# A graph network on one core: the edge sums of layer 0 taken from feature-major attributes, the mask spread by its load, zero fills of 1 MB in three regions

## The chip, the core and the metric

The kernel runs on one core of a Trainium2 chip. The core has TensorE (PE, with its weight loads PEld), VectorE (DVE), ScalarE (ACT), GpSimd (POOL) and SyncE (SP), and 16 DMA engines that serve the transfers issued by SP, ACT and POOL. The metric is the time of one execution in microseconds (us) on the device; lower is better.

## The reference

There are 50000 nodes and 25000 edges with 128 features each. The edges are sorted by `dst`, and `dst` is drawn as 50000 u^2, so that low node numbers have more edges.

```python
# layer 0
sums = segment_sum(edge_attr, dst, num_segments=num_nodes)
counts = segment_sum(ones, dst, num_segments=num_nodes)
agg = sums / maximum(counts, 1.0)[:, None]
h = relu(concatenate([x, agg], axis=-1) @ W1 + b1)
x = layernorm(x + h @ W2 + b2)
# layer 1: attention over edges, eight heads of 16
q, k, v = split(x @ qkv_w.T + qkv_b, 3, axis=1)
scores = (q[tgt] * k[src]).reshape(-1, H, hd).sum(-1) * hd ** -0.5
ex = exp(scores - segment_max(scores, tgt)[tgt])
w = ex / segment_sum(ex, tgt)[tgt]
x = layernorm(x + segment_sum(v[src] * w, tgt) @ out_w.T + out_b)
```

## The kernel before, in words

The work is cut into groups of 512: 49 groups of edges (`EG`) and 98 groups of nodes (`NG`). Three stages follow one another.

**Edge sums** (49 groups). The sum over the edges of one node is a running sum along the edge axis that starts again where `dst` changes. It is one scan over a tile with features on partitions and 512 edges in the free direction (L742): `state = same * state + attr`, where `same` is 1 when an edge has the node of the edge before it. The attributes come from memory with edges on partitions, so PE first turns them round, four transposes of 128x128 into a bank (L969). The mask `same` comes as one row on one partition (`mask_load`, L285); PE spreads it over 128 partitions by a matmul with a row of ones (L972), and ACT copies it from the bank into `same_sb` (L513). DVE scans. PE turns the sums back (L980), and DVE (two tiles, L748) and ACT (two tiles, L519) multiply each row by one over its count and write `rows`. POOL then scatters the 512 rows of the group into `table_d` with four indirect transfers (L410); rows that are not the last of their node are skipped. SP loads attributes and masks four groups ahead (L268, L285); both wait for `a_T`, PE's transposes of the group four before.

**Zero fills.** Nodes without edges need zeros in `table_d`, so ACT's queue writes all its 25.6 MB beforehand: 49 fills of 512 KB (`zero_fill`, L491). Thirteen go out before ACT's first group. From there on there are three in every four groups, each waiting for the fill that used its semaphore before, and `zeroed` counts how far the fills are done. POOL waits for it before it scatters, and SP before it loads a group of the table.

**Nodes** (98 groups, six lags). SP loads `xn` from `x` (L370) and `an` from the table (L361, `mean_load`), the second after waiting for the scatters that it needs. PE transposes both (L999), multiplies by W1 in six passes (L1013) and by W2 (L1024); ACT and DVE do the splits, the relu and two layer norms; SP stores the result. PE starts this stage only after all of `a_mean` (L985, L986). POOL's gathers for layer 1 run beside it as soon as the rows are stored.

**Layer 1** (49 groups of edges) begins when all rows are stored.

Each engine has a queue that is written out in program order: the `steps` helper writes the first groups out, puts the middle ones into a loop, and writes the last ones out. What an engine waits for is named by semaphores in the code. On SP the order ahead of the node stage is: the loads of all edge groups, the bias, four groups of `layer1_loads` (`src_idx` and `reset_sb`, L333 and L336), then `mean_load(0)`.

Of the kernel before, what the change touches and what calls it, by code (L numbers as in the profile page):

```python
# [29 lines left out]
ZROWS = -(-NODES // (EG * P))  # L44
ZSTEP = P * ZROWS
ZFILLS = 3
ZFIRST = EG - 1 - EG // 4 * ZFILLS
# [6 lines left out]
def build(nc, x, attr, dst_tile, next_tile, src_tile, dst_row, prev_row, first_dst, last_dst, w1, b1, w2, b2, qkv_wT, qkv_b, out_wT,  # L54
# [9 lines left out]
    with ctx:  # L64
# [24 lines left out]
        zeros = sb("zeros", [P, 4 * P])  # L89
# [8 lines left out]
        needs = sb("needs", [P, 3])  # L98
        needs_i = sb("needs_i", [1, 3 * P], I32)
        need_scattered = needs_i[:, 0:NG]  # L100
        need_stored = needs_i[:, P:P + EG]
        need_zeroed = needs_i[:, 2 * P:2 * P + EG]
# [7 lines left out]
        attr_sb = sb("attr_sb", [P, 4, TILES, P])  # L110
# [4 lines left out]
        attr_tail = sb("attr_tail", [P, TILES, P])  # L115
# [22 lines left out]
        def lend(tensor, n, cols, dt=F32, parts=P):  # L138
# [16 lines left out]
        zbase_i, zbase_f, zbase_c = lend(o2, 7, EG, I32, EG), lend(o2, 8, EG, parts=EG), lend(o2, 9, EG, parts=EG)  # L155
# [3 lines left out]
        same_sb = an[:, 3, :, :].rearrange("p j f -> p (j f)").bitcast(BF16).rearrange("p (a e) -> p a e", e=GROUP)  # L159
# [4 lines left out]
        xs = attr_sb  # L164
# [8 lines left out]
        mx = sb("mx", [P, 4, GROUP + 1])  # L173
        rden = sb("rden", [P, TILES, HEADS])
        z3, o3 = xn, an
        xd = sb("xd", [P, 2, GROUP])
        same_row = xd[0:1, :, :].rearrange("p a e -> p (a e)").bitcast(BF16).rearrange("p (a e) -> p a e", e=GROUP)
# [8 lines left out]
        names = """weights_in ident_in bias_row_in zero_first rows_in tiles_in attr_tail_in zeroed bias_out bias_in masks_out rcount_out rcount_in  # L186
            consts_set zeros_set iota_done gate_sp gate_dve setup_v setup_t setup_c gate
            a_T a_same a_scan a_back a_mean a_mean_act
# [5 lines left out]
        zero_out = [sem(f"zero_out{k}") for k in range(ZFILLS)]  # L194
# [47 lines left out]
        def node_zeros(g, k):  # L242

            per = ZSTEP // GROUP
            assert ZSTEP % GROUP == 0 and 4 % per == 0
            return g // per + 1 if isinstance(g, int) else (g - k) // per + k // per + 1
# [13 lines left out]
        def _(sp):  # L260
# [21 lines left out]
            def mask_load(g, k):  # L282
                wait(sp, s["a_T"], g - 3)
# [9 lines left out]

            sp.wait_ge(s["zeros_set"], 2)
            full = (EDGES - (EG - 1) * GROUP) // P
            rest = EDGES - (EG - 1) * GROUP - full * P
            tail = attr[(EG - 1) * GROUP:, :]
            sp.dma_start(attr_tail[:, 0:full, :], tail[0:full * P, :].rearrange("(j p) f -> p j f", p=P))\
                .then_inc(s["attr_tail_in"], 16)
            sp.dma_start(attr_tail[0:rest, full, :], tail[full * P:full * P + rest, :])\  # L300
                .then_inc(s["attr_tail_in"], 16)
# [13 lines left out]
            def edge_load(g, k, _=None):  # L315
                if not isinstance(g, int) or 4 <= g < EG - 1:
                    attr_load(g, k)
                if not isinstance(g, int) or 4 <= g < EG:
                    mask_load(g, k)
# [26 lines left out]
            for g in range(4):  # L346
# [776 lines left out]
```

## Time and profile before

| | us |
|---|---|
| median of 3 runs | 1322.15 |
| lowest and highest run | 1320.78, 1326.81 |
| span of the profiled execution | 1316.5 |
| setup and first fills, until ACT's first group | 0 to 31.3 |
| edge sums, from there to PE's first node transpose | 31.3 to 140.1 |
| node stage, to PE's first transpose of layer 1 | 140.1 to 743.3 |
| layer 1, to the end | 743.3 to 1316.5 |

The profiled execution has no time of its own beside its span; its span is 5.65 us below the median of the runs. The stages are read by who starts what first: the first row of a line in the order of time begins a stage.

### The profile page before, as it was taken

What the parts mean: (1) busy time and instruction counts of PE and PEld (TensorE: products, weight loads), DVE (VectorE), ACT (ScalarE), POOL (GpSimd) and SP (SyncE); (2) the same over time, 40 slices, a digit from 0 to 9 for tenths busy, and PEclk for the clock granted to TensorE, in tenths of its full rate; (3) what the DMA queues carried; (4) which work ended last, traced back from release to release, by engine and by line L of the source; (5) the groups of instructions that cost most, each with busy time, mean ns of one, the idle gap of its engine ahead of it and who ended that gap; (6) DMA issues with size and microseconds to landing.
All of it is one profiled execution on the core that took longest, in us unless ns stands there. A gap on an engine that the chain in (4) does not pass through costs nothing. (4 is left out here: it accounts for less than half of the span.)

```text
span 1316.5 us, 26379 instructions
## 1 busy us (share of the span) xinstructions
PE 1081.6 (82%) x5888; PEld 788.1 (60%) x5888; DVE 1081.2 (82%) x3658; ACT 917.1 (70%) x2055; POOL 818.0 (62%) x792
## 2 busy tenths in 40 slices
PE   1787899999999999999999188877777777777762
PEld 0555688888888888888888145544444444444442
DVE  3888488998989898898989379999888878887882
ACT  0555478898988889898889455676646665666582
POOL 0677777777777741221212664777777777777776
PEclk9888899999999999999999598999989998999885
DMA  7999567767777776665655321112111212222111
GB/s 264 342 328 330 179 180 219 223 213 230 221 230 230 229 216 184 196 190 186 197 184 176 110 51 43 36 45 46 50 52 51 56 53 55 55 56 56 49 41 36
DMA packets 145073, 193.89 MB, mean 147 GB/s; under 512 B 36459, under 2 KB 70744, under 8 KB 145018
## 3 DMA queue, kind: packets, MB, share of 16 engines
q1 hardware_dynamic: 105998, 123.63, 30.7%
q0 software_dynamic: 25088, 43.70, 12.0%
q10 hardware_dynamic: 13932, 26.02, 5.6%
q14 instruction: 43, 0.35, 0.1%
q8 instruction: 12, 0.20, 0.1%
HBM read 97.82 MB, written 102.96 MB: 153 GB/s over the span
## 5 line engine op out<-in xcount | busy, mean ns | idle before, releaser
L417 POOL DMA_INDIRECT rows<-table_scratch,gather_i x196 | 197.2, 1006 | 250.2 <-SPq L386 192.6
L417 POOL DMA_INDIRECT attr_sb<-table_scratch,src_idx x196 | 209.3, 1068 | 78.7 <-issue 74.7
L410 POOL DMA_INDIRECT out<-an,out_idx x196 | 216.3, 1104 | 64.7 <-issue 61.3
L410 POOL DMA_INDIRECT table_scratch<-rows,scatter_i x196 | 194.4, 992 | 97.1 <-issue 50.6
L1024 PE MATMUL bank<-w_sb,hT 128*128 128x128 f32 x1568 | 201.1, 281 | 0.0
L1024 PEld LDWEIGHTS bank<-w_sb,hT 128*128 128x128 f32 x1568 | 182.4, 191 | 22.2 <-issue 22.2
L550 ACT ACTIVATE o<-o,nb,rs 128x128 f32<-128x128 f32 x392 | 160.8, 487 | 0.0
L601 ACT ACTIVATE xT<-bank 128x512 f32<-128x512 f32 x49 | 29.3, 597 | 164.5 <-PE bank L1046 164.5
L565 ACT ACTIVATE hT<-bank,b_sb 128x512 f32<-128x512 f32 x196 | 122.4, 676 | 5.4 <-PE bank L1013 5.4
L557 ACT ACTIVATE x<-x,nb,rs 128x128 f32<-128x128 f32 x294 | 123.0, 486 | 2.6 <-DVE nb L779 2.6
L534 ACT ACTIVATE x_hi<-bank 128x512 fp32r<-128x512 f32 x98 | 58.6, 598 | 69.0 <-PE bank L999 69.0
L1043 PE MATMUL bank<-ident,attr_sb 128*128 128x128 f32 x196 | 32.9, 293 | 84.0 <-DMA attr_sb<-table_scratch,src_idx 84.0
L1043 PEld LDWEIGHTS bank<-ident,attr_sb 128*128 128x128 f32 x196 | 23.0, 146 | 119.8 <-DMA attr_sb<-table_scratch,src_idx 91.6
L1013 PE MATMUL bank<-x_hi,w_hi 128*128 128x512 f32 x196 | 85.1, 434 | 0.0
L794 DVE BATCH_NORM_STATS2 st<-x 128x6 f32<-128x128 f32 x392 | 84.7, 278 | 0.0
L813 DVE BATCH_NORM_STATS2 st<-o 128x6 f32<-128x128 f32 x392 | 82.2, 272 | 0.3
L593 ACT ACTIVATE an<-xn,nb,rs 128x128 f32<-128x128 f32 x196 | 80.2, 489 | 0.4 <-DVE nb L873 0.4
L894 DVE TENSOR_TENSOR xn<-bank,rows 128x512 f32<-128x512 f32 x49 | 33.9, 691 | 55.5 <-PE bank L1073 55.5
L1013 PE MATMUL bank<-a_hi,w_hi 128*128 128x512 f32 x196 | 77.1, 393 | 0.0
L1013 PE MATMUL bank<-x_hi,w_lo 128*128 128x512 f32 x196 | 76.9, 392 | 0.0
L742 DVE TENSOR_TENSOR_SCAN sumT<-an,sumT,bank 128x512 f32<-128x512 bf16 x48 | 61.3, 1277 | 18.5 <-ACT an L513 16.9
L776 DVE TENSOR_TENSOR x_lo<-bank,x_hi 128x512 fp32r<-128x512 f32 x98 | 67.6, 690 | 10.8 <-ACT x_hi L534 10.7
(157 smaller groups left out, 2868.2 us busy)
## 6 DMA issues: line engine op xcount, KB each, us to landing
table_scratch<-zeros ACTq DMA_DIRECT2D x49, 512.0 KB, 6.8
an<-table_scratch SPq DMA_DIRECT2D x98, 256.0 KB
xn<-x SPq DMA_DIRECT2D x98, 256.0 KB
table_scratch<-x SPq DMA_DIRECT2D x98, 256.0 KB
out<-o SPq DMA_DIRECT2D x98, 256.0 KB
attr_sb<-attr SPq DMA_DIRECT2D x48, 256.0 KB
reset_sb<-reset_scratch SPq DMA_DIRECT2D x49, 128.0 KB, 3.0
table_scratch<-rows,scatter_i POOLq DMA_INDIRECT x196
```

Source lines behind the costliest of these rows:

```text
L410: pool.indirect_dma_start(out=target, out_offset=bass.IndirectOffsetOnAxis(ap=index[:, j:j + 1], axis=0), in_=source(j), in_offset=None, b ...
L417: pool.indirect_dma_start(out=target(j), out_offset=None, in_=source, in_offset=bass.IndirectOffsetOnAxis(ap=index[:, j:j + 1], axis=0), b ...
L550: i = nc.scalar.activation(o2[:, m, j, :], o2[:, m, j, :], ACT.Identity, bias=nb2[:, m, j:j + 1], scale=rs2[:, m, j:j + 1])
L557: i = nc.scalar.activation(x1[:, m, j, :], x1[:, m, j, :], ACT.Identity, bias=nb1[:, m, j:j + 1], scale=rs1[:, m, j:j + 1])
L565: i = nc.scalar.activation(hT[:, m % 2, c, :], banks[2 + 2 * (m % 2) + c][:, :], ACT.Relu, bias=b1_sb[:, c:c + 1])
L593: i = nc.scalar.activation(o3[:, m, j, :], z3[:, m, j, :], ACT.Identity, bias=nb3[:, m, j:j + 1], scale=rs3[:, m, j:j + 1])
L742: V.tensor_tensor_scan(sumT[:, k, :], same_sb[:, k % 2, :], banks[k % 2][:, :], start, ALU.mult, ALU.add).then_inc(s["a_scan"], 1)
L776: V.tensor_tensor(x_lo[:, k % 2, :], banks[0][:, :], x_hi[:, k % 2, :], ALU.subtract)
L794: i = V.bn_stats(st1[:, kz % 2, j, :], x1[:, kz, j, :])
L813: i = V.bn_stats(st2[:, kr % 2, j, :], o2[:, kr, j, :])
L1013: i = T.matmul(bank[:, :], left, right[:, m % 2, :], start=(n == 0), stop=(n == 5))
L1024: i = T.matmul(bank[:, j * P:(j + 1) * P], hT[:, m % 2, c, j * P:(j + 1) * P], w2_sb[:, c, :], start=False, stop=(c == 1 and j == TILES - 1))
```

## The change

What it does, part by part:

- The host hands over the attributes with features on partitions, group by group (`attrT`, padded to 49 full groups). A group is loaded as 128 rows of 2 KB. The transposes L969, `attr_tail` and its two loads are gone.
- `same_sb` is loaded by SP for all 128 partitions from the one row in memory, 128 packets of 1 KB a group. The matmul L972 and the copy L513 are gone; DVE scans straight from the two loaded tiles.
- All four tiles of a group are scaled by ACT; DVE's two are gone. The copies of `rcount_t` move from DVE to ACT.
- Loads of attributes and masks wait for `a_scan`, DVE's scan of the group four before.
- The fills are 24 of 1 MB (8 KB a partition, from `zeros`, now a part of `mx`) and a tail of 848 rows. Ten go out at the start, five more one by one ahead of every eighth group, the last ten together after ACT's group 40. No fill waits for another. Three semaphores count three regions of the table (fills 0 and 1, 2 to 9, 10 to 24); POOL waits for region 0 and by register for the others, with two register loads a group in place of one; SP waits by region.
- The split of the biases moves from DVE to POOL. The four `layer1_loads` move from before `mean_load(0)` to SP's node group 12. The start value of `mx` is written after the node stage, behind a wait for all fills.

```diff
+ZREGIONS = (0, 2, 10, ZNUM)
+ZLOOP = 5
...
             def attr_load(g, k):
-                wait(sp, s["a_T"], g - 3)
+                wait(sp, s["a_scan"], g - 3)
                 stand(sp, "gate_sp")
-                sp.dma_start(attr_sb[:, k, :, :],
-                             attr[bass.ds(g * GROUP, GROUP), :].rearrange("(j p) f -> p j f", p=P))\
+                sp.dma_start(attr_sb[:, k, :], attrT[bass.ds(g, 1), :, :].rearrange("g p e -> (g p) e"))\
                     .then_inc(attr_in[k], 16)
...
-                sp.dma_start(same_row[:, k, :], same_d[bass.ds(g * GROUP, GROUP)].unsqueeze(0))\
+                sp.dma_start(same_sb[:, k, :],
+                             same_d[bass.ds(g * GROUP, GROUP)].unsqueeze(0).to_broadcast((P, GROUP)))\
                     .then_inc(same_in[k], 16)
...
-                    pool.wait_ge(s["zeroed"], pool.value_load(need_zeroed[:, g:g + 1], min_val=1, max_val=EG))
+                    pool.wait_ge(zero_out[0], region_zeroed(0))
+                    fills = [pool.value_load(need_zeroed[r - 1][:, g:g + 1], min_val=1, max_val=region_zeroed(r))
+                             for r in (1, 2)]
+                    pool.wait_ge(zero_out[1], fills[0])
+                    stand(pool, "gate")
+                    pool.wait_ge(zero_out[2], fills[1])
...
+            for z in range(ZREGIONS[2]):
+                zero_fill(z)
+            act.wait_ge(s["setup_t"], 5)
...
             def mean_act(g, k, q):
-                if inside(g, EG):
-                    act.wait_ge(s["a_T"], g + 1)
-                    wait(act, s["a_scan"], g - 1)
-                    nc.scalar.activation(same_sb[:, k % 2, :], banks[4 + k % 2][:, :], ACT.Copy)\
-                        .then_inc(s["a_same"], 1)
                 h, m = g - 1, (k - 1) % 4
                 if inside(h, EG):
                     act.wait_ge(s["a_back"], h + 1)
-                    for j in range(TILES // 2, TILES):
+                    for j in range(TILES):
...
+            for part in range(ZLOOP):
+                zero_fill(ZREGIONS[2] + part)
+                for g in range(part * 8 + 1, part * 8 + 9):
+                    mean_act(g, g % 4, g // 4)
+            for z in range(ZREGIONS[2] + ZLOOP, ZNUM):
+                zero_fill(z)
+            for g in range(ZLOOP * 8 + 1, EG + 1):
+                mean_act(g, g % 4, g // 4)
...
             def sums(g, k, _=None):
+                dve.wait_ge(same_in[k], slot_count(g, k, 16))
+                dve.wait_ge(attr_in[k], slot_count(g, k, 16))
+                wait(dve, s["a_back"], g - 3)
+                wait(dve, s["a_scan"], g)
+                start = 0.0 if isinstance(g, int) and g == 0 else sumT[:, (k - 1) % 4, GROUP - 1:GROUP]
+                V.tensor_tensor_scan(sumT[:, k, :], same_sb[:, k, :], attr_sb[:, k, :], start,
+                                     ALU.mult, ALU.add).then_inc(s["a_scan"], 1)
```

On ACT's queue the first fills and groups stood like this before; `table_scratch` is `table_d`, `an` is the copy of the mask and `rows` are the scaled sums.

```order
L491 DMA table_scratch<-zeros 256x1x512 x13
L513 ACT_TABLE_LOAD
L513 ACTIVATE an<-bank 128x512
L491 DMA table_scratch<-zeros 256x1x512
L513 ACTIVATE an<-bank 128x512
L519 ACTIVATE rows<-bank,rcount_t 128x128 x2
```

After the change the same place, and the end of the edge sums, read as follows on ACT's queue.

```order
L491 DMA table_scratch<-mx 128x2048 x10
L502 ACT_TABLE_LOAD
L502 ACTIVATE rcount_t<-bank 128x98 x2
L491 DMA table_scratch<-mx 128x2048
L511 ACTIVATE rows<-bank,rcount_t 128x128 x32
...
L491 DMA table_scratch<-mx 128x2048 x9
L494 DMA table_scratch<-mx 848x1x128
L511 ACTIVATE rows<-bank,rcount_t 128x128 x36
L529 ACTIVATE x_hi<-bank 128x512
```

The fills moved from between all groups to the front, to every eighth group and to one block of ten ahead of the last nine groups; the mask's copy is gone and the scaled rows have doubled.

On SP's queue the passage from the edge loads to the node loads stood like this before; `xd` holds the mask's row.

```order
L285 DMA xd<-same_scratch 1x512
L323 DMA bias<-bias_scratch 3x256
L333 DMA src_idx<-src_i 128x4
L336 DMA reset_sb<-reset_scratch 128x512
...
L352 TENSOR_LOAD needs_i
L352 ISA x2
L361 DMA an<-table_scratch 128x512
L370 DMA xn<-x 128x512
```

After the change the same passage on SP's queue has these rows.

```order
L255 DMA attr_sb<-attrT 128x512
L271 DMA xd<-same_scratch 128x512
L300 DMA bias<-bias_scratch 3x256
L326 TENSOR_LOAD needs_i
L326 ISA x2
L339 DMA an<-table_scratch 128x512
L351 DMA xn<-x 128x512
```

The eight loads for layer 1 have left this place, the last group's attributes have come to it, and the mask's load is now 128 partitions wide.

## Rows read from the trace of the kernel before

**Rows 1.** The page: busy time, and the span in 40 slices.

```profile
span 1316.5 us, 26379 instructions
PE 1081.6 (82%) x5888; PEld 788.1 (60%) x5888; DVE 1081.2 (82%) x3658; ACT 917.1 (70%) x2055; POOL 818.0 (62%) x792
...
PE   1787899999999999999999188877777777777762
...
DMA  7999567767777776665655321112111212222111
```

**Rows 2.** Stretches: start:end, length, busy us of each engine, PEclk, DMA share, GB/s.

```profile
0.00:4.00 4.00, 0.00 (x0) 0.00 (x0) 1.44 (x8) 0.00 (x0) 0.86 (x8) 1.00 0.48 119
24.00:28.00 4.00, 0.00 (x0) 0.00 (x0) 0.00 (x0) 0.00 (x0) 0.00 (x0) 1.00 1.07 404
31.00:136.00 105.00, 81.81 (x427) 56.38 (x427) 84.25 (x143) 59.37 (x146) 73.98 (x76) 0.85 1.03 334
600.00:650.00 50.00, 50.00 (x310) 41.30 (x309) 44.92 (x208) 45.06 (x114) 7.97 (x8) 1.00 0.59 184
```

**Rows 3.** Order of time: start, us, engine, line, [idle before <-releaser].

```profile
0.91 0.48 DVE L670 MEMSET zeros<- 128x512 f32 x1 [0.91 <-PEq L1116]
3.82 0.26 DVE L681 CAST hT<-hT 128x196 f32<-128x196 int32 x1 [1.59 <-DMA hT<-prev_row]
20.66 3.28 ACTq L491 DMA_DIRECT2D table_scratch<-zeros  x2
28.73 1.19 SPq L268 DMA_DIRECT2D attr_sb<-attr  x1
31.32 1.28 ACT L513 ACT_TABLE_LOAD   x1 [31.32 <-issue]
41.78 0.54 ACTq L491 DMA_DIRECT2D table_scratch<-zeros  x1
127.40 0.97 POOL L410 DMA_INDIRECT table_scratch<-rows,scatter_i  x1 [0.30 <-issue]
127.95 0.49 SPq L333 DMA_DIRECT2D src_idx<-src_i  x1
134.44 0.65 SPq L370 DMA_DIRECT2D xn<-x  x1
140.16 1.09 PE L999 MATMUL bank<-ident,xn 128*128 128x128 f32 x4 [2.87 <-DMA xn<-x]
...
743.35 1.09 PE L1043 MATMUL bank<-ident,attr_sb 128*128 128x128 f32 x4 [19.15 <-DMA attr_sb<-table_scratch,src_idx]
```

**Rows 4.** The edge sums, 31 to 150 us, grouped by line.

```profile
L742 DVE TENSOR_TENSOR_SCAN sumT<-an,sumT,bank 128x512 f32<-128x512 bf16 x48 | 61.3, 1277 | 18.5 <-ACT an L513 16.9 <-issue 0.7 <-PE bank L980 0.6
L980 PE MATMUL bank<-ident,sumT 128*128 128x128 f32 x196 | 39.5, 335 | 32.1 <-DVE sumT L742 31.3 <-issue 0.3
L519 ACT ACTIVATE rows<-bank,rcount_t 128x128 f32 (+1 forms) x98 | 30.6, 364 | 26.8 <-PE bank L980 26.4
L513 ACT ACTIVATE an<-bank 128x512 bf16<-128x512 f32 x49 | 29.1, 597 | 19.8 <-PE bank L972 8.4 <-DVE sumT L742 6.8 <-issue 4.1
L748 DVE TENSOR_SCALAR rows<-bank,rcount_t 128x128 f32 (+1 forms) x98 | 28.7, 334 | 0.3 <-PE bank L980 0.3
```

**Rows 5.** The scan's own answer: durations, first and last start.

```profile
L742 DVE TENSOR_TENSOR_SCAN sumT<-an,sumT,bank x48: 1269/1280/1281, 34.6 to 135.3; 128x512 f32<-128x512 bf16 x48
```

**Rows 6.** POOL's scatters, their own answer: durations, first and last start.

```profile
L410 POOL DMA_INDIRECT table_scratch<-rows,scatter_i x196: 967/972/1378, 39.2 to 292.0; - x196
```

**Rows 7.** DMA queues from 2 to 136 us: packets, MB, share of the 16 engines.

```profile
DMA packets 45717, 43.03 MB, mean 321 GB/s; under 512 B 4466, under 2 KB 32513, under 8 KB 45711
q10 hardware_dynamic: 13863, 25.89, 54.6%
q1 hardware_dynamic: 29498, 14.74, 38.0%
q0 software_dynamic: 2350, 2.35, 5.5%
```

**Rows 8.** DMA queues from 136.5 to 139.5 us, where q1 loads rows of 2 KB.

```profile
q1 hardware_dynamic: 490, 0.87, 78.1%
```

**Rows 9.** DMA queues from 900 to 1100 us, and the mask load there.

```profile
q1 hardware_dynamic: 7776, 2.44, 5.9%
...
reset_sb<-reset_scratch SPq DMA_DIRECT2D x19, 128.0 KB, 3.0
```

**Rows 10.** DMA queues from 300 to 600 us.

```profile
q1 hardware_dynamic: 29376, 53.49, 54.5%
```

**Rows 11.** DMA queues from 31 to 136 us: q10 carries the fills.

```profile
q10 hardware_dynamic: 10634, 20.48, 55.4%
q1 hardware_dynamic: 24692, 12.20, 40.1%
```

More of the change, by code:

```diff
@@ L173, in build @@
         mx = sb("mx", [P, 4, GROUP + 1])
+        zeros = mx[:, :, :].rearrange("p a e -> p (a e)")[:, 0:ZROWS * P]
         rden = sb("rden", [P, TILES, HEADS])
@@ L193, in build @@
         attr_in = [sem(f"attr_in{k}") for k in range(4)]
-        zero_out = [sem(f"zero_out{k}") for k in range(ZFILLS)]
+        zero_out = [sem(f"zero_out{k}") for k in range(len(ZREGIONS) - 1)]
         dst_in = [sem(f"dst_in{k}") for k in range(4)]
@@ L240, in node_rows, with region_zeroed, last_fill @@
             return t[bass.ds(node_base(g), GROUP), :].rearrange("(p j) f -> p j f", j=TILES)
[L242 to L246, printed above, removed]
+        def region_zeroed(r):
+            return 16 * (ZREGIONS[r + 1] - ZREGIONS[r]) + (1 if r else 0)
+        def last_fill(rows):
+            return min(-(-rows // ZSTEP), ZNUM)
         def stand(eng, gate):
@@ L344, in layer1_loads @@
                         .then_inc(out_idx_in[m], 16)
-            for g in range(4):
-                layer1_loads(g, g)
             sp.wait_ge(s["needs_made"], 1)
@@ L356, in mean_load @@
                 stand(sp, "gate_sp")
-                sp.wait_ge(s["zeroed"], node_zeros(g, k))
-                if isinstance(g, int) and g == 3:
-                    sp.wait_ge(s["a_scan"], EG)
+                if isinstance(g, int):
+                    for r in range(len(zero_out)):
+                        if last_fill(node_base(g) + GROUP) > ZREGIONS[r]:
+                            sp.wait_ge(zero_out[r], region_zeroed(r))
+                else:
+                    for r in range(len(zero_out)):
+                        sp.wait_ge(zero_out[r], region_zeroed(r))
                 stand(sp, "gate_sp")
@@ L365, in node_io @@
             def node_io(g, k, _=None):
+                if isinstance(g, int) and g == 12:
+                    for q in range(4):
+                        layer1_loads(q, q)
                 if inside(g, NG):
@@ L515, in mean_act @@
+            for z in range(ZREGIONS[2]):
+                zero_fill(z)
+            act.wait_ge(s["setup_t"], 5)
+            for b in range(2):
+                nc.scalar.activation(rcount_t[:, b * (ET // 2):(b + 1) * (ET // 2)],
+                                     banks[6][:, b * P:b * P + ET // 2], ACT.Copy).then_inc(s["rcount_set"], 1)
+            act.wait_ge(s["rcount_set"], 2)
+            def mean_act(g, k, q):
                 h, m = g - 1, (k - 1) % 4
@@ L755, in _ @@
+            steps(dve, EG, 0, sums)
             dve.wait_ge(s["weights_in"], 16 * 8)
@@ L829, in _ @@
             steps(dve, NG, 6, node_dve)
+            for r in range(len(zero_out)):
+                dve.wait_ge(zero_out[r], region_zeroed(r))
+            V.memset(mx[:, 0, 0:1], -FAR).then_inc(s["e_carry"], 1)
+            dve.wait_ge(s["e_carry"], 1)
             def edge_dve(g, k, q):
@@ L951, in _ @@
             pe.wait_ge(s["setup_v"], 29)
-            for c in range(3):
+            for c in range(4):
                 i = T.transpose(banks[7][0:1, c * P:(c + 1) * P], needs[:, c:c + 1], ident[:, :])
@@ L958, in _ @@
                     .then_inc(s["setup_t"], 1)
-            pe.wait_ge(s["attr_tail_in"], 32)
             def edge_sums(g, k, _=None):
-                if inside(g, EG):
-                    last = isinstance(g, int) and g == EG - 1
-                    if not last:
-                        pe.wait_ge(attr_in[k], slot_count(g, k, 16))
-                    wait(pe, s["a_scan"], g - 1)
-                    for j in range(TILES):
-                        src = attr_tail[:, j, :] if last else attr_sb[:, k, j, :]
-                        T.transpose(banks[k % 2][:, j * P:(j + 1) * P], src, ident[:, :])
-                    pe.wait_ge(same_in[k], slot_count(g, k, 16))
-                    T.matmul(banks[4 + k % 2][:, :], ones3[0:1, :], same_row[:, k, :], start=True, stop=True)\
-                        .then_inc(s["a_T"], 1)
                 h, m = g - 1, (k - 1) % 4
```

153 lines of the change are left out of this document (53 added, 100 removed).

## The prediction

> **What bounds the kernel now.** I read the page first [rows 1]. PE is at 9 from slice 5 to slice 21, falls to 1, and stays at 7 to 8. Outside the first four or five slices nothing in this diff removes work. In the node stage PE is busy 50.00 of 50.00 us at full clock [rows 2], so that stage takes as long as it takes from the moment it starts. The stages behind it begin when it has stored its rows. The whole kernel therefore moves with one moment, PE's first transpose of nodes at 140.16 us [rows 3], and the question is where that moment goes.
>
> Ahead of it are the edge sums. DVE's scans run from 34.6 to 135.3, 48 of them, so a group takes (135.3 - 34.6)/47 = 2.14 us [rows 5]. The scan itself is 1.28; DVE's scaling adds 28.7/49 = 0.59, and the scan sits idle for 18.5 us, 16.9 of it for ACT's copy of the mask [rows 4]. So a group is a round trip: PE, ACT, DVE and back. The same stretch is also full for the DMA engines: share 1.03 at 334 GB/s [rows 2]. Both limits are near each other, and the diff takes one away and leaves the other.
>
> **What the change takes from the engines.** Per group DVE keeps one scan, 1.28 us plus about 0.05 between scans: 1.33. ACT loses the mask's copy (0.60) and gets four tiles where two took 30.6/49 = 0.62; I take 1.14 to 1.24 for four. PE keeps 39.5/49 = 0.81 [rows 4]. All lie beside one another, so the engines alone could do a group in 1.33 us in place of 2.14. The first load that has to wait for its turn, group 4, was issued at 28.73 behind the weights [rows 3]. I leave it there, land it at 33, and 45 scans at 1.33 then end at 93. With 4 us to PE's first node transpose the engine floor is 97.
>
> **What the DMA engines have to carry.** I count DMA time as the share of the 16 engines times the stretch. The 134 us from 2 to 136 hold 43.03 MB [rows 7]. The fills' queue took 0.546 x 134 = 73.2 us for 25.89 MB, 2.83 us per MB. SP's queue, mostly 512 B packets, took 50.9 us for 14.74 MB, 3.45 per MB. The 19 scatter groups of POOL in it took 0.055 x 134 = 7.4 us, 0.39 a group. Of the new work:
> - Fills. 15 of the 25 stand ahead of ACT's group 40: 15.73 MB and 0.2 of other loads, at 2.83 gives 45 us. I assume that rows of 8 KB cost per MB what rows of 2 KB do; no row shows an 8 KB row of a fill.
> - Attributes, 49 x 0.262 = 12.85 MB in packets of 2 KB. Bounds: 0.781 x 3 / 0.87 = 2.69 us per MB [rows 8] and 0.545 x 300 / 53.49 = 3.06 [rows 10]. I take 2.83: 36.4 us (34.6 to 39.3). It was 12.6 MB at 3.45, 43.4 us, so this edit gives 7 back.
> - Masks, 49 x 128 packets of 1 KB, 6.42 MB. They cost almost nothing before (49 packets). The nearest row is the same kind of load in layer 1: 0.059 x 200 = 11.8 us of q1 for 19 of them, 0.62 each, with the index loads in it [rows 9]. The lower end is bytes at 2.83, 0.37 each. I take 0.50: 24.5 us (18 to 30).
> - Weights and setup on SP's queue: 14.74 less 12.6 of attributes and about 1 of tails and loads for later, 1.2 MB, 4 us.
> - Scatters of about 16 groups by then, 6.2 us.
>
> The sum is 116 us of DMA time. The stretch from 31 to 136 shows share 1.03 [rows 2], so 113 us of clock. It begins at 2 us, and about 1 us is lost to the thin start (share 0.48 from 0 to 4). So the last edge loads would land at 116, if nothing of the last ten fills came between. But these go out after ACT's group 40, when some four groups are still to be loaded: 1.6 MB. With equal shares as much of the fills passes beside them, 4.5 us, giving 120. Behind the last load come a scan, the transposes and ACT's four tiles, 1.3 + 0.7 + 1.2 and waits between: 4 us. PE starts on nodes at 124, 16 us before 140.16.
>
> **Gain the diff moves elsewhere.** Before, PE waited 2.87 us for `xn` [rows 3], since SP issued eight loads of layer 1 (one of them at 127.95) before the node loads. Now they come at node group 12. There SP has four groups of lead, 24 us at some 6 us a group (98 between 140 and 743 [rows 3]), to hide 5 us of issuing; were the lead gone they would cost those 5. The longer clearing of `zeros`, 2048 columns at 0.48 us per 512 = 1.9, still ends before DVE's next work at 3.82 [rows 3]. The bias split on POOL, the second register load per group (49 of them) and the wait ahead of `mx` lie beside idle time: POOL's scatters run from 39 to 292 us [rows 6], over 150 us into the node stage without holding it up, and all fills are down long before layer 1. If POOL's cover went, 49 register loads at the 0.30 that POOL idles between transfers [rows 3] would cost 15 us. Copying `rcount_t` on ACT, two small copies, happens while the DMA engines are behind anyway. I cost these at nothing.
>
> **Two rules of the Trainium skill against the trace.** The row shows that the DMA engines moved 404 GB/s for 4 us, fills with 512 B loads beside them [rows 2]. The Trainium skill, DMA: Bandwidth & Descriptors, section Specifications, puts memory at about 358 GB/s for a core. By bytes the work up to the last edge load is 40.0 MB: 15.7 of fills, 12.9, 6.4, 1.4 of setup, 2.0 of scatters and 1.6 of the last fills. That would take 112 us at that figure, and PE would start at 119, an estimate from that page; by the row's 404 it is 99 us and a start at 107. The trace goes above the page here, for a short stretch.
> In the stretch from 31 to 136, SP's queue passed 24692 packets and the fills 10634 [rows 11], so packets were not passed one for one. The same page, section Queues, rings and completion order, says that an engine takes turns between queues packet by packet; that would speak against fills of 8 KB a row beside loads of 1 and 2 KB, and it is the page behind the last rival.
>
> **The rivals.**
> (a) *DMA-bound as summed*: start at 115 to 131, the terms at their inner bounds. Time 1322 - 16 = 1306, range 1297 to 1313. Chance 0.45.
> (b) *The DMA engines carry it faster.* Share 1.07 at 404 GB/s is seen for 4 us. Then 40.0 MB take 99 us and PE starts at 3 + 99 + 4 = 106 or 107, still behind the engine floor of 97. Gain 33: 1289. For it: larger rows. Against it: 334 GB/s as the long mean. Chance 0.22, from 1288 to 1296.
> (c) *The masks eat the gain.* With masks at 0.62, attributes at 3.06 and share 1.00: 45 + 39.3 + 30.4 + 4 + 6.2 = 125, start at 3 + 125 + 4.5 + 4 = 137. Gain 3: 1319 (1313 to 1322). Chance 0.13.
> (d) *ACT is held at the block of ten fills; no gain.* Where a queue is full, a fill of 512 KB takes about 1.6 us to issue, against 0.54 when it isn't [rows 3]: 3.3 us per MB. If the limit counts bytes, 8.4 of the last 9.9 MB are issued at that rate, 28 us, from ACT's group 40 at about 102 on. Nine groups of 1.2 follow: 141. Time 1323, the change doing nothing. If it counts rows, 8 a DMA engine for a fill in place of 16, most of it goes out at once, which I think likelier. Chance 0.10.
> (e) *Slower: the last ten fills go ahead of the last groups.* Place: the DMA engines, at the loads of groups 44 to 48. If all 9.9 MB pass first, 28 us stand where I put 4.5: start at 148, 1330. It is slower by over 0.5% from a start at 146.8 on, that is when more than 22 of the 28 us, 7.9 MB, pass first. Against it: only loads of four groups are left to be delayed, and packets of SP's queue outnumbered the fills' [rows 11]. Chance 0.10.
>
> **Numbers.** The median of runs is 1322.15, and the sum is made on the profiled execution, whose span is 5.65 us shorter; I take the moved start off the median: 1322.15 - 16 = 1306. 0.5%, 6.6 us, is about what a measurement of this kernel tells from no change. Faster: all of (a) and (b) and 0.03 of (c), 0.70. Within: the rest of (c) and (d), 0.20. Slower: (e), 0.10. The range goes from (b) to the end of (c), 1289 to 1321, which leaves out (d) and (e); (a) alone has 1297 to 1313.
>
> **What would show it.** Right: PE's first node transpose near 124, the DMA share at 1.0 from 4 to 120 us, scans that wait for the loads of `attr_sb` or the mask and not for an engine, about 1.7 us from scan to scan; the node stage still some 600 us long, PE at 50 of 50. (b) shows as over 370 GB/s over the stretch, (c) as q1 above 65 us of DMA time, (d) as ten issues of fills with 3 us each on ACT's queue, (e) as a hole in the scans after group 44 with the fills' queue full. The prediction is wrong altogether if the node stage gets longer by what it starts earlier, for instance through loads of `an` held up by scatters or by fills that are still under way.

## The result, and the profile after

The changed kernel takes 1332.65 us (median of 4 runs, 1327.71 to 1335.12) against 1322.37 for the kernel before beside it: ratio 1.0075, interval [1.0052, 1.0099]. It is slower by 0.75%; 1306 was predicted, and the time lies outside the range. The profiled execution took 1327.71, the lowest of the four, with a span of 1325.9.

The page of the changed kernel: busy times, PE in 40 slices, DMA share, and the costliest row of the edge sums.

```profile
span 1325.9 us, 25602 instructions
...
PE 1051.9 (79%) x5644; PEld 769.0 (58%) x5644; DVE 1056.9 (80%) x3551; ACT 916.2 (69%) x2106; POOL 834.7 (63%) x796
...
PE   0553599999999999999999188788767777787662
...
DMA  9899656666777776655555321121112222222111
...
L719 DVE TENSOR_TENSOR_SCAN sumT<-xd,sumT,attr_sb 128x512 f32<-128x512 bf16 x48 | 61.7, 1284 | 57.7 <-DMA xd<-same_scratch 56.8
```

The engines lost the work that the diff takes from them: PE 29.7 us, DVE 24.3 [rows 1]. The scan now stands idle for 57.7 us, and 56.8 of it end with the landing of a mask; before, it was 18.5 us, mostly for ACT [rows 4].

Stretches of the changed kernel (start:end, length, busy us of each engine, PEclk, DMA share, GB/s): the even middle of the edge sums, their end, and the node stage.

```profile
46.00:106.00 60.00, 35.65 (x128) 22.89 (x128) 42.39 (x33) 36.16 (x128) 47.50 (x42) 1.00 0.88 299
108.00:142.00 34.00, 8.23 (x31) 5.18 (x29) 9.21 (x8) 9.27 (x34) 26.49 (x25) 1.00 1.02 395
600.00:650.00 50.00, 50.00 (x322) 42.15 (x321) 45.30 (x216) 44.70 (x110) 8.52 (x9) 1.00 0.61 195
```

The same kernel in order of time (start, us, engine, line, [idle before <-releaser]), at the three places where something changed. L491 and L494 are fills, L255 and L271 the loads of attributes and mask, L719 is the scan, L511 ACT's scaling of rows. The third line shows the last five of the seven fills that ACT issues in one go from 109.46 on.

```profile
3.79 7.98 ACTq L491 DMA_DIRECT2D table_scratch<-mx  x10
...
35.67 0.47 SPq L255 DMA_DIRECT2D attr_sb<-attrT  x1
...
112.26 6.09 ACTq L491 DMA_DIRECT2D table_scratch<-mx  x5
...
118.39 1.31 ACTq L494 DMA_DIRECT2D table_scratch<-mx  x1
...
119.75 2.18 ACT L511 ACTIVATE rows<-bank,rcount_t 128x128 f32<-128x128 f32 x8 [10.00 <-issue]
...
121.47 1.28 DVE L719 TENSOR_TENSOR_SCAN sumT<-xd,sumT,attr_sb 128x512 f32<-128x512 bf16 x1 [6.46 <-DMA xd<-same_scratch]
...
134.62 1.28 DVE L719 TENSOR_TENSOR_SCAN sumT<-xd,sumT,attr_sb 128x512 f32<-128x512 bf16 x1 [5.27 <-DMA xd<-same_scratch]
...
141.77 1.28 DVE L719 TENSOR_TENSOR_SCAN sumT<-xd,sumT,attr_sb 128x512 f32<-128x512 bf16 x1 [5.86 <-DMA xd<-same_scratch]
...
147.39 1.11 PE L956 MATMUL bank<-ident,xn 128*128 128x128 f32 x4 [1.23 <-ACT rows L511]
...
208.30 0.60 SPq L310 DMA_DIRECT2D src_idx<-src_i  x1
...
214.31 0.36 SPq L351 DMA_DIRECT2D xn<-x  x1
...
217.87 0.66 PE L956 MATMUL bank<-ident,xn 128*128 128x128 f32 x4 [2.07 <-DMA xn<-x]
...
752.31 1.09 PE L1000 MATMUL bank<-ident,attr_sb 128*128 128x128 f32 x4 [18.67 <-DMA attr_sb<-table_scratch,src_idx]
```

Read it from the back. Layer 1 begins at 752.31 instead of 743.35 [rows 3], 8.96 us later, which is the whole difference of the spans (9.4) but 0.4. PE's first node transpose comes at 147.39 instead of 140.16: 7.23 of the 8.96. The rest lies in the node stage, where the transposes at 217.87 wait 2.07 for `xn`.

These are the starts of some scans, which is the quickest way to see where the edge sums lost what they had won:

| scan | 0 | 4 | 24 | 40 | 44 | 45 | 46 | 47 | 48 | first node transpose |
|---|---|---|---|---|---|---|---|---|---|---|
| before | 33.2 | 41.4 | 83.0 | 118.2 | 126.5 | 129.0 | 130.7 | 133.4 | 135.3 | 140.2 |
| after | 24.4 | 41.5 | 78.5 | 108.2 | 121.5 | 128.1 | 134.6 | 141.8 | 143.7 | 147.4 |

At scan 40 the changed kernel is 10 us ahead; at scan 45 it is 0.9 us ahead, and from scan 46 on it is behind. Scans 44 to 47 stand 6.6 to 7.2 us apart, and in this time ten fills are under way.

DMA queues of the changed kernel from 112 to 128 us (packets, MB, share of the 16 engines; q10 carries the fills, q1 SP's loads).

```profile
DMA packets 1673, 6.69 MB, mean 418 GB/s; under 512 B 292, under 2 KB 576, under 8 KB 1013
...
q10 hardware_dynamic: 739, 5.40, 80.3%
q1 hardware_dynamic: 642, 0.91, 15.3%
```

With both queues full, SP's gets 642 packets through in 16 us beside 739 of the fills, 40 a microsecond. A group has 128 of attributes and 128 of the mask: 6.4 us. That is what stands between the scans. The first 2 us of this stretch had only 18 of SP's packets; from 114 to 128 us it is 624 beside 632.

The block also holds ACT, which issues its ten fills from 108.61 to 119.70 and stands idle for 10.00 us. Here that is hidden: ACT has caught up at 125.7 and then waits 4.84 us for PE, which waits for scan 45, which waits for its mask.

### The profile page after: what moved, and what is told of

Read it like the earlier page. It is cut to its first block and busy times, and to the rows that moved or that the text cites. A ratio compares the mean times of both kernels' runs of the same rounds, so it can differ in the third digit from the quotient of the medians.

```text
span 1325.9 us, 25602 instructions
## 1 busy us (share of the span) xinstructions
PE 1051.9 (79%) x5644; PEld 769.0 (58%) x5644; DVE 1056.9 (80%) x3551; ACT 916.2 (69%) x2106; POOL 834.7 (63%) x796
## 5 line engine op out<-in xcount | busy, mean ns | idle before, releaser
L392 POOL DMA_INDIRECT table_scratch<-rows,scatter_i x196 | 206.5, 1053 | 92.5 <-issue 52.9
L981 PEld LDWEIGHTS bank<-w_sb,hT 128*128 128x128 f32 x1568 | 182.4, 191 | 22.2 <-issue 22.2
L552 ACT ACTIVATE x<-x,nb,rs 128x128 f32<-128x128 f32 x294 | 123.0, 486 | 2.6 <-DVE nb L748 2.6
L719 DVE TENSOR_TENSOR_SCAN sumT<-xd,sumT,attr_sb 128x512 f32<-128x512 bf16 x48 | 61.7, 1284 | 57.7 <-DMA xd<-same_scratch 56.8
L939 PE MATMUL bank<-ident,sumT 128*128 128x128 f32 x196 | 54.0, 433 | 54.5 <-DVE sumT L719 45.2
L511 ACT ACTIVATE rows<-bank,rcount_t 128x128 f32<-128x128 f32 x196 | 55.6, 370 | 53.5 <-PE bank L939 43.4
L939 PEld LDWEIGHTS bank<-ident,sumT 128*128 128x128 f32 x196 | 35.3, 217 | 73.0 <-DVE sumT L719 54.3
```

The lines of the kernel that those rows point to most:

```text
L392: pool.indirect_dma_start(out=target, out_offset=bass.IndirectOffsetOnAxis(ap=index[:, j:j + 1], axis=0), in_=source(j), in_offset=None, b ...
L552: i = nc.scalar.activation(x1[:, m, j, :], x1[:, m, j, :], ACT.Identity, bias=nb1[:, m, j:j + 1], scale=rs1[:, m, j:j + 1])
L719: V.tensor_tensor_scan(sumT[:, k, :], same_sb[:, k, :], attr_sb[:, k, :], start, ALU.mult, ALU.add).then_inc(s["a_scan"], 1)
L939: i = T.transpose(banks[2 + m % 2][:, j * P:(j + 1) * P], sumT[:, m, j * P:(j + 1) * P], ident[:, :])
L981: i = T.matmul(bank[:, j * P:(j + 1) * P], hT[:, m % 2, c, j * P:(j + 1) * P], w2_sb[:, c, :], start=False, stop=(c == 1 and j == TILES - 1))
```

## The experiments

Each ratio is to the kernel before, run beside it. The stage times of all runs come first, each from one profiled execution, since the arguments use them side by side. "Start" is PE's first node transpose, "layer 1" its first transpose there.

| kernel | ratio [interval] | scan 40 | 44 | 48 | start | layer 1 | nodes take |
|---|---|---|---|---|---|---|---|
| before | 1 | 118.2 | 126.5 | 135.3 | 140.2 | 743.3 | 603.2 |
| after | 1.0075 [1.0052, 1.0099] | 108.2 | 121.5 | 143.7 | 147.4 | 752.3 | 604.9 |
| late10 | 1.0066 [1.0043, 1.0089] | 107.3 | 114.2 | 120.5 | 124.2 | 749.8 | 625.6 |
| rows2k | 1.0093 [1.0065, 1.0121] | 104.6 | 113.9 | 142.6 | 148.1 | 756.6 | 608.6 |
| masks4 | 0.9951 [0.9925, 0.9977] | 98.9 | 107.5 | 121.5 | 128.7 | 738.6 | 609.9 |
| spread_l1 | 1.0061 [1.0040, 1.0082] | 107.7 | 121.5 | 144.0 | 147.6 | 751.1 | 603.5 |
| front2 | 1.0128 [1.0085, 1.0172] | 114.5 | 137.5 | 151.3 | 155.0 | 763.7 | 608.7 |
| spread15 | 0.9931 [0.9906, 0.9955] | 108.1 | 114.6 | 121.0 | 124.7 | 734.9 | 610.3 |
| even512 | 1.0021 [1.0006, 1.0037] | 116.4 | 124.6 | 134.5 | 138.2 | 745.1 | 606.9 |
| both | 0.9865 [0.9842, 0.9888] | 99.3 | 106.3 | 112.6 | 116.3 | 724.4 | 608.1 |
| both2 | 0.9855 [0.9831, 0.9878] | 101.3 | 107.9 | 114.5 | 118.2 | 725.1 | 606.8 |
| before_fills | 0.9852 [0.9826, 0.9879] | 101.7 | 108.6 | 115.4 | 119.4 | 726.5 | 607.1 |
| even_masks4 | 0.9898 [0.9868, 0.9928] | 100.2 | 108.2 | 116.1 | 119.7 | 729.6 | 609.9 |

### late10: the block of ten fills behind ACT's last edge group

```diff
+            for g in range(ZLOOP * 8 + 1, EG + 1):
+                mean_act(g, g % 4, g // 4)
             for z in range(ZREGIONS[2] + ZLOOP, ZNUM):
                 zero_fill(z)
-            for g in range(ZLOOP * 8 + 1, EG + 1):
-                mean_act(g, g % 4, g // 4)
```

> The changed kernel with its last ten fills moved behind ACT's last edge group; nothing else differs. Theory P (the block of ten fills stands in the DMA engines beside the last loads, and each packet of 1 or 2 KB waits out one of 8 KB): the scans after group 44 keep the 1.8 us of the groups before in place of about 7, PE's first node transpose comes near 127 instead of 147, and the time falls by some 18 to 20 us, to about 1313. Rival M (the masks' own transfers set the end): the first node transpose moves by under 5 us. A third possibility: the fills now stand beside the first node loads and hold those up by as much as they gave.

The start comes 23.2 us earlier, at 124.2, and the holes between the last scans are gone: from 44 to 48 it takes 6.3 us in place of 22.2. So the block is what delayed them. Yet the kernel stays slower than the one before, 1329.2 us where about 1313 was expected; it is the third possibility. Its order of time, from the first node transposes on:

```profile
123.91 9.87 ACTq L491 DMA_DIRECT2D table_scratch<-mx  x7
124.23 1.12 PE L956 MATMUL bank<-ident,xn 128*128 128x128 f32 x4 [1.23 <-ACT rows L511]
...
137.24 1.09 PE L956 MATMUL bank<-ident,xn 128*128 128x128 f32 x4 [11.05 <-DVE a_lo L752]
...
161.83 1.12 PE L956 MATMUL bank<-ident,xn 128*128 128x128 f32 x4 [6.40 <-DMA xn<-x]
```

The same block now does two other things. ACT issues it from 123.0 to 135.1, and its splits of node group 0 wait behind it: PE stands for 11 us (the releaser named is DVE's `a_lo`, and DVE's splits themselves wait 12.9 us for ACT's `x_hi`). Then the node loads on SP's queue wait among the fills, 6.4 us at 161.83. The nodes take 20.7 us longer than in the changed kernel. The block costs time at either place, by another path at each.

### rows2k: the same fills as rows of 2 KB

```diff
-                    act.dma_start(table_d[base:base + ZSTEP, :].rearrange("(p r) f -> p (r f)", p=P), zeros)\
+                    act.dma_start(table_d[base:base + ZSTEP, :].rearrange("(p a b) f -> p a (b f)", p=P, b=4),
+                                  zeros[:, 0:4 * P].unsqueeze(1).to_broadcast((P, ZROWS // 4, 4 * P)))\
```

> The changed kernel with each 1 MB fill written as four rows of 2 KB a partition, read from 512 of the zero columns; bytes, order and places of all fills are as they were. Theory P: what counts is the length of the packet that stands between two packets of SP's queue. With 2 KB a turn the last loads pass at 3 to 4 us a group instead of 7, the weights sooner too, and PE's first node transpose comes at 130 to 137. Rival B (the block's bytes stand ahead of the loads, whatever their packets): the last groups still take 7 us each and nothing moves.

The loads do get past these fills faster. DMA queues from 12 to 30 us, while ten fills are under way:

```profile
q10 hardware_dynamic: 2871, 5.72, 81.8%
q1 hardware_dynamic: 2038, 1.46, 24.7%
```

From 12 to 18 us SP's queue was partly empty. From 20 to 30 us, with both full, the same query gives:

```profile
q10 hardware_dynamic: 1497, 2.97, 76.5%
q1 hardware_dynamic: 1490, 0.99, 30.6%
```

That is one for one again, 149 packets of SP's a microsecond, where the changed kernel passed 49 from 20 to 34 us (682, beside 722 of the fills). But the start is 148.1, as late as with 8 KB and not the 130 to 137 expected, by another mechanism. In order of time:

```profile
107.06 24.84 ACTq L491 DMA_DIRECT2D table_scratch<-mx  x7
...
139.81 4.05 DVE L720 TENSOR_TENSOR_SCAN sumT<-xd,sumT,attr_sb 128x512 f32<-128x512 bf16 x3 [20.82 <-PE bank L940]
```

ACT is held for 24.84 us by seven fills, 3.5 each, cannot scale rows, and the scan waits 20.8 us for a buffer. This is rival (d), with its 3.3 us per MB. So what holds ACT grows with the number of rows: ten fills of 8 KB rows went out in 8.0 us at the start of the changed kernel, the same bytes in as many fills of 2 KB rows in 27.4. It doesn't vanish with 8 KB rows: seven of these took 8.89 us in the block, where one alone took 0.34.

### masks4: the mask is loaded for the first four groups alone

```diff
                     attr_load(g, k)
-                    mask_load(g, k)
...
-                dve.wait_ge(same_in[k], slot_count(g, k, 16))
+                dve.wait_ge(same_in[k], 16)
```

> The changed kernel with the mask loaded for the first four groups only; later scans use those masks again, so the sums are of other segments, but all other work is the same. It gives the price of 45 mask loads. Theory P: the block of fills still holds up the last attribute loads, whose packets are now half as many, so the last groups take 3 to 4 us each instead of 7; with the groups before at 1.5 instead of 1.8, PE's first node transpose comes near 124. Rival M expects the same sign and no step at group 44 at all: scans 1.33 us apart to the end, first node transpose under 112.

DMA queues from 108 to 124 us:

```profile
q10 hardware_dynamic: 669, 4.88, 74.2%
q1 hardware_dynamic: 665, 1.20, 19.6%
```

One for one again, with almost only 2 KB rows on SP's side: bytes a microsecond went up by a third, packets did not. The last groups, with half the packets, come at about 3.5 us each, as expected, and rival M's scans without a step are ruled out. The start is 18.7 us earlier, at 128.7 where 124 was expected. It is no clean price of a mask: 9.3 of the 18.7 us are won by scan 40, the rest among the ten fills, and PE's first node transpose waits 4.72 us for `xn`, which SP's queue brings.

### spread_l1: layer 1's first loads one pair a node group

```diff
-                if isinstance(g, int) and g == 12:
-                    for q in range(4):
-                        layer1_loads(q, q)
+                if isinstance(g, int) and 10 <= g < 14:
+                    layer1_loads(g - 10, g - 10)
```

> The changed kernel with the four pairs of layer 1 loads given to node groups 10, 11, 12 and 13, one pair each, instead of all at 12. Theory L (SP has under 4 us of lead for the loads of xn, and the block of eight issues takes 6): the step of 2.2 us between PE's node groups 11 and 12 is gone, and nothing else moves; the time falls by 2.2 us, to about 1330.4. Rival: the step comes from the DMA work of the four reset loads and stays, spread over four groups.

In the profile the hole shrinks but isn't gone as expected: from the transposes of node group 11 to those of 12 it takes 6.76 us, with 8.14 in the changed kernel and 5.91 elsewhere. The whole time, 1.0061 against 1.0075, can't tell a microsecond from nothing.

### front2: two fills at the start, the block of nine kept

```diff
-            for z in range(ZREGIONS[2]):
+            for z in range(ZREGIONS[1]):
                 zero_fill(z)
-            for part in range(ZLOOP):
-                zero_fill(ZREGIONS[2] + part)
-                for g in range(part * 8 + 1, part * 8 + 9):
-                    mean_act(g, g % 4, g // 4)
-            for z in range(ZREGIONS[2] + ZLOOP, ZNUM):
+            for g in range(1, ZLOOP * 8 + 1):
+                if g % 3 == 1:
+                    zero_fill(ZREGIONS[1] + g // 3)
+                mean_act(g, g % 4, g // 4)
+            for z in range(ZREGIONS[2] + ZLOOP + 1, ZNUM):
                 zero_fill(z)
```

> The changed kernel with two fills at the start in place of ten; fills 2 to 15 go out one ahead of every third edge group of ACT, and the block ahead of the last nine groups holds nine fills instead of ten. Theory P: the weights and the loads of group 4 no longer take turns with 8 KB packets, so the fifth scan comes near 28 in place of 41.6; the groups then run at about 2.1 us, slower than 1.8 by the fills among them, and the block of nine still holds up the last ones at 7 us each, so PE's first node transpose comes at 138 to 144. Rival B (total bytes set the end, wherever the fills are): the same 147 as before within 2 us.

The slowest of all, and the start of 155.0 is a miss; 138 to 144 was expected. Scan 4 comes at 30.0, 11 us earlier than in the kernel before, but a fill for every third group makes the groups from 24 to 40 take 2.26 us where one for every eighth gave 1.86, at a DMA share of 0.94; scan 40 is 6 us later than in the changed kernel. Then the block does what it did:

```profile
124.54 1.32 DVE L719 TENSOR_TENSOR_SCAN sumT<-xd,sumT,attr_sb 128x512 f32<-128x512 bf16 x1 [4.86 <-DMA xd<-same_scratch]
131.10 1.28 DVE L719 TENSOR_TENSOR_SCAN sumT<-xd,sumT,attr_sb 128x512 f32<-128x512 bf16 x1 [5.25 <-DMA xd<-same_scratch]
137.55 1.28 DVE L719 TENSOR_TENSOR_SCAN sumT<-xd,sumT,attr_sb 128x512 f32<-128x512 bf16 x1 [5.16 <-DMA xd<-same_scratch]
144.04 1.28 DVE L719 TENSOR_TENSOR_SCAN sumT<-xd,sumT,attr_sb 128x512 f32<-128x512 bf16 x1 [5.21 <-DMA xd<-same_scratch]
```

### spread15: the ten fills of the block one each to node groups 0 to 9

```diff
-            for z in range(ZREGIONS[2] + ZLOOP, ZNUM):
-                zero_fill(z)
...
+                if isinstance(g, int) and 15 + g < ZNUM:
+                    zero_fill(15 + g)
```

> The changed kernel with the block of ten fills given to ACT's node groups 0 to 9, one each, and SP's written-out node groups extended by eight so that no load waits for fills that it doesn't need. Theory P with what late10 showed (a block of ten holds ACT for 12 us in issuing and the node loads for longer): the first node transpose comes at 124 as in late10, and with one fill a group the node stage has no hole longer than 1 us but the known 2.2 at group 12; layer 1 begins at 727 to 731 and the time is about 1306, 14 to 16 us under the kernel before. Rival N (the node stage can't start early, since its table loads wait for scatters or its loads for fills anyway): holes of 10 to 20 us in the first ten node groups, and a time of 1320 or more.

Start 124.7, as in late10, and here it is kept: the nodes take 610.3 us, 5.4 more than in the changed kernel in place of 20.7. Layer 1 begins 17.4 us earlier than there, and the ratio is 0.9931. Beside the place of ten fills only SP's written-out node groups differ, eight more of them.

The expected 727 to 731 for layer 1 and 1306 us are missed all the same, by 4 and by 6. PE's node groups 10 and 11 come 9.0 and 8.8 us after the ones before, in place of 5.9. Ahead of group 10 PE waits 2.90 us for `xn`, with the tail fill (L494) issued at 174.17 under way. The second step has no wait for a load: after the wait PE is granted half its clock, the level of 1.2 GHz, for 6 us, and does half the matmuls. The stretches around it:

```profile
183.00:186.00 3.00, 0.10 (x2) 0.07 (x2) 1.63 (x9) 0.34 (x1) 2.39 (x3) 0.87 0.95 324
186.00:192.00 6.00, 6.00 (x19) 5.02 (x20) 3.97 (x18) 4.06 (x11) 4.47 (x6) 0.50 0.74 238
192.00:198.00 6.00, 6.00 (x39) 4.98 (x38) 3.42 (x20) 3.50 (x10) 4.47 (x6) 1.00 0.73 168
```

So a wait of 2.9 us cost some 6 us here.

### even512: no block anywhere, all fills ahead of the nodes

```diff
-ZROWS = 16
+ZROWS = 8
...
-ZREGIONS = (0, 2, 10, ZNUM)
+ZREGIONS = (0, 4, 20, ZNUM)
...
+            for g in range(1, EG + 1):
+                if ZREGIONS[1] + g - 1 < ZNUM:
+                    zero_fill(ZREGIONS[1] + g - 1)
```

> The changed kernel with 49 fills of 512 KB (4 KB a partition), four at the start and then one ahead of every ACT group, all before the node stage, as many bytes in the same stretch as in the kernel before and none in a block. It prices the DMA work of the new loads alone. Theory M2 (before the fills' placement, the sum of DMA time is what limits: 25.6 MB of fills and 19.3 MB of loads): no hole anywhere, about 2.4 us a group, first node transpose at 138 to 146, no gain over the kernel before in spite of 1.33 us of DVE work a group. Theory P alone (only blocks of 8 KB packets hurt): first node transpose under 130.

The middle of the edge sums, and the queues from 2 to 136 us:

```profile
46.00:106.00 60.00, 27.09 (x98) 17.15 (x96) 32.06 (x25) 27.78 (x98) 47.84 (x40) 1.00 1.03 399
```

```profile
DMA packets 27579, 49.50 MB, mean 369 GB/s; under 512 B 4546, under 2 KB 14147, under 8 KB 27572
...
q10 hardware_dynamic: 8373, 25.92, 48.6%
q1 hardware_dynamic: 16961, 21.35, 46.9%
```

Here nothing is uneven, and the start is 138.2: two microseconds ahead of the kernel before, 1.0021 as a whole. With all 26 MB of fills ahead of the nodes the DMA engines are the limit, at share 1.03 for 60 us on end, and SP's queue, with the new attributes and masks, carries 21.35 MB where it carried 14.74 [rows 7]. That is what theory M2 expected. Evenness alone doesn't make the change pay.

### both, both2 and before_fills: fills spread into the node stage, with and without the change

`both` issues two fills at the start, eight one at a time ahead of every fourth edge group, and 15 in node groups 0 to 14, with layer 1's first loads at groups 16, 18, 20 and 22. `both2` gives the 15 to every second node group, and those loads to 33 to 36. `before_fills` is the kernel before, its matmul and copy of the mask and its transposes of the attributes included, with the fills of `both`: their places, their rows of 8 KB in place of 2 KB, and no fill that waits for another.

```diff
-            for z in range(ZREGIONS[2]):
+            for z in range(ZREGIONS[1]):
                 zero_fill(z)
...
+            for g in range(1, ZLOOP * 8 + 1):
+                if g % 4 == 1 and ZREGIONS[1] + g // 4 < ZREGIONS[2]:
+                    zero_fill(ZREGIONS[1] + g // 4)
+                mean_act(g, g % 4, g // 4)
...
+                if isinstance(g, int) and 10 + g < ZNUM:
+                    zero_fill(10 + g)
```

> Both moves at once: two fills at the start, eight ahead of every fourth edge group up to 29, fifteen in ACT's node groups 0 to 14, and the layer 1 loads one pair each at node groups 16, 18, 20 and 22. Theory P: the fifth scan near 28, first node transpose near 105, node stage as long as before (603 us), time about 1287, faster than both kernels. Rival N: the node stage fills the gap with waits and the time stays above 1310.

> As the kernel called both, but the fifteen fills of the node stage go out at every second node group, up to group 28, and the layer 1 loads at groups 33 to 36; SP's and ACT's written-out node groups are longer for it. Theory P: with 1 MB per 12 us instead of per 6 us beside some 220 GB/s of node transfers the holes of both (5 us in groups 8 to 15) go, layer 1 begins near 720 and the time is about 1299. Rival: the scatters behind region 2, now complete only near 290 us, hold up the table loads of the groups past 40, and the time rises over that of both.

> The kernel before with only the fills changed, placed as in both: 1 MB fills, two at the start, eight among the first thirty edge groups, fifteen in the node groups 0 to 14, three regions. Attributes, mask matmul, copies, scaling and the place of the layer 1 loads stay as they were. If the fills' placement is the whole gain and the feature-major loads give nothing, the first node transpose comes at 114 to 118 as in both and the time is 1304. If the round trip of 2.1 us a group over PE, ACT and DVE is what holds it once the fills are out of the way, the scans run from about 20 to 125, the first node transpose comes at 124 to 130 and the time is 1306 to 1312.

All three come out alike: 0.9865, 0.9855 and 0.9852. For `both` that is a miss: it starts at 116.3 and takes 1303.6 us, with 105 and 1287 expected, and between 46 and 106 us its DMA share is 0.94. `both2` (725.1 and 1301.7 us, 720 and 1299 expected) is no faster beyond noise. `before_fills` falls between its two cases in the start and below both in time, 1302.0. The first node transpose of `both`, then rows of `before_fills`: its middle, its scans from 20 to 150 us, and its first node transpose.

```profile
116.27 1.11 PE L955 MATMUL bank<-ident,xn 128*128 128x128 f32 x4 [1.23 <-ACT rows L510]
```

```profile
46.00:106.00 60.00, 49.73 (x288) 33.20 (x288) 54.72 (x96) 38.73 (x96) 45.65 (x48) 0.91 0.80 258
```

```profile
L747 DVE TENSOR_TENSOR_SCAN sumT<-an,sumT,bank 128x512 f32<-128x512 bf16 x48 | 61.4, 1278 | 8.6 <-ACT an L519 8.1
```

```profile
119.41 0.63 PE L1009 MATMUL bank<-ident,xn 128*128 128x128 f32 x4 [2.02 <-issue]
```

The kernel before, with only its fills changed, starts its nodes at 119.4, 20.8 us earlier than it did, and its scans wait for ACT's copy and hardly for anything else. The changed data path, with the same placement, starts at 116.3 and is not faster as a whole. So the gain that the experiments found is that of the fills, and the feature-major attributes with the mask by load are worth nothing that was measured with the fills placed like this. How much of it is the fills' place and how much their longer rows or the waits between them that are gone wasn't run on the kernel before. One reserve: the profiled execution of `before_fills` took 1307.38, 5.3 over its median, with a layer 1 of 579.1 us where the other kernels have 572 to 576; the ratio rests on six runs, the stage times on this one.

### even_masks4: even512 without 45 masks

> The kernel called even512 with masks loaded for the first four groups only (later scans use those again, so the sums are of other segments). It prices 45 mask loads where the DMA engines are full and no fill stands in a block: 5.9 MB. By their bytes at the 399 GB/s of even512 the first node transpose moves from 138 to 123; by 0.5 us each, the term of my sum, to 116; if engines and latency limit instead, it moves by under 5 us.

Edits and omission are those of even512 and masks4 together. The start goes from 138.2 to 119.7, 18.5 us for 45 masks or 0.41 each, between the two prices that were expected. The share is 1.03 and 1.04 from 46 to 106 us in the two kernels and no block stands in either, so this is the clean price, of masks where the DMA engines are full: 128 packets of 1 KB each, 5.9 MB in all, take 18.5 us, where at the 411 GB/s of that stretch their bytes would take 14.3 (an estimate).

## Why the prediction was wrong

**The step that failed.** "With equal shares as much of the fills passes beside them, 4.5 us, giving 120." That sentence shared bytes; the queues shared packets. 642 of SP's packets passed beside 739 of the fills' while nearly each fill packet was 8 KB and SP's were mostly 1 or 2, so 0.91 MB passed beside 5.40. Against the start without the block, 124.2 and 124.7 in late10 and spread15, the block cost 23 us where the sum had 4.5. By the rule of turns between queues in the Trainium skill, DMA: Bandwidth & Descriptors, section Queues, rings and completion order, the trace agrees: 642 to 739, and 624 to 632 from 114 us on. The trace shows these counts, not the order inside one DMA engine.

Rival (e) had the place, the start (148; it was 147.4) and the time (1330). Its sum let all 9.9 MB of the block pass ahead of the last loads, and by turns of one packet that is nearly what came: 9.65 MB of fills from 110 to 143 us. Its threshold was summed wrongly, in favour of "not slower": 116 + x + 4 reaches 146.8 at x = 26.8 of the 28 us, not at 22.

**The reading behind it.** I gave (e) 0.10 because SP's packets outnumbered the fills' by 24692 to 10634 [rows 11]. The numbers were right and the conclusion was not: in the kernel before, from the fourth group on, a fill waits for the fill four groups earlier, so no more than three are out at a time, in rows of 2 KB. Such a ratio tells what was issued, not how the engines choose when both queues are full. A full stretch was in the trace too, 24 to 28 us at 404 GB/s [rows 2], and counting packets by queue there was the look that I didn't take: it gives 334 of SP's beside 685 of the fills', so where the DMA engines were busiest SP's packets did not outnumber the others at all.

**The DMA sum.** Without the block it said 116 + 4 = 120; measured were 124.2 and 124.7. Two terms were off in the kernel's favour: masks cost 0.41 each (even512 to even_masks4), not 0.50, and rows of 8 KB 2.45 us per MB (44.1% of 144 us for 25.88 MB, from 2 to 146), not 2.83. What was missing is idle time: the share was 0.88 from 46 to 106 where I had 1.03. My reading of it, argued and not tested: SP has four groups of buffers, one fill passing in turn with their loads empties them, and until the next load is issued the DMA engines have less to do than they could. The tail of 4 us is right: 143.7 to 147.4 is 3.7.

**The moved loads.** "There SP has four groups of lead, 24 us at some 6 us a group". It hadn't: `xn` for the transposes at 217.87 was issued at 214.31, behind the eight loads of 208.30 to 214.2, and PE waited 2.07 us. SP issues `xn` of a group some 4 us ahead, since it waits for the buffer of the group four before. The price was 2.2 us (8.14 less 5.91), with 5 named as the bound.

**What held.** The engine floor of 1.33 us a group: where the loads are there, scans follow each other that fast (114.24 and 115.56 in late10), and the scans' waits in the changed kernel ended with loads, 56.8 of 57.7 us. The node stage as one block that follows its start: 603.2 and 604.9 us. POOL's register loads, the biases and the copies of `rcount_t` cost nothing that shows in these stage times. Rival (d) was half right: with rows of 8 KB the block held ACT for 11.1 us, not 28, and rows2k showed the long case. In the changed kernel the late masks hide it. Had the loads been in time, nine groups of 1.2 us behind 119.7 would still have put the start at about 132 (an estimate), 8 us behind late10.

**The warning at the end.** The prediction named a node stage that gets longer by what it starts earlier, through fills still under way. late10 is that case: 625.6 us against 603.2. An earlier start alone isn't a gain; 23 us of it shrank to 2.5 at layer 1.

**What stays open.** Whether the kernel before gains by the place of its fills alone, with rows of 2 KB, wasn't run. Whether a short block issued by another engine than ACT would be harmless wasn't run. Layer 1's length varied between 572 and 579 us from profile to profile, for no reason found. And both2 against before_fills, 0.9855 and 0.9852, leaves room for some 4 us in either direction for the data path.

## What to carry to other kernels

Before bulk transfers in long rows are put beside loads that something waits for, count packets and not bytes: while both queues are full a load of n short packets waits out about n long ones. Issue bulk one transfer at a time where the DMA engines have room (here the node stage, share 0.71 from 200 to 300 us in the kernel before, without fills), not in a block: here a block delayed the loads and held the engine that issued it. A ratio of packets in a trace shows how queues share only over a stretch in which both have a backlog.

## What the runs showed of the hardware

- Two full queues passed 8 KB packets beside 1 and 2 KB ones nearly one for one: 739 and 642, 722 and 682, 669 and 665. With fills of 2 KB rows it was 1497 and 1490, so the turn isn't a whole transfer either: a 1 MB fill there has 512 rows to the 128 of a load.
- How long issuing a block holds the engine grew with its rows: ten fills of 1 MB went out in 7.98 us as 8 KB rows, in 27.43 us as 2 KB rows.
- After a wait of 2.90 us PE was granted 0.50 of its clock from 186 to 192 us in spread15, and 1.00 again from 192 on.
- The DMA engines kept 395 to 418 GB/s over 14 to 34 us of fills and loads together, 399 over 60 us in even512 and 411 over 60 us in even_masks4.
